# Quantised attention in 252 tiles of 128 rows, with ScalarE reciprocals and GpSimd quotients

## The edit

The attention's tiles become full. The 12 heads of two sequences are packed as three blocks of 8 units of 16 rows; q is spread over a zero-padded matrix of 128 x 2688 columns for each block (GpSimd fills it with a mask), so that one product over all 128 partitions gives a tile of 128 rows of scores, whatever heads they belong to. 12 blocks of 21 tiles are 252 tiles, 63 groups of four. The loops over rounds are unrolled, the buffers deepened (`e` 4, `pw` 3, `up`, `whole`, `r`, `pT` 2). In the attention's loop `whole` and `pw` go from VectorE to GpSimd, all distances to ScalarE; ScalarE makes 1/e by `Ln` and one `Exp` over four tiles, and GpSimd multiplies it by the row sum and rounds, tile by tile. v is the stationary side of the last product, and the output arrives transposed, so the output projection needs no transposes. The residual's passes are spread over ScalarE, GpSimd and VectorE, one sequence at a time. In the range of the scores VectorE's passes are the same, on 63 groups.

```diff
 def scores_range(nc, m, q):
+                    first, second = kint[:, c, 0:KP], kint[:, c, T - KP:T]
+                    pool.tensor_tensor(pairs[:, c % 2, 0, :], first, second, ALU.add).then_inc(s["pair"], 1)
+                    pool.tensor_tensor(pairs[:, c % 2, 1, :], first, second, ALU.subtract).then_inc(s["pair"], 1)
+                    for i in range(UH):
+                        pool.tensor_scalar(qpad[:, c, T * i:T * i + T], i8[:, c % 2, 0, :], qy[:, 5:6], q["mask"][:, i:i + 1],
+                                           ALU.add, ALU.mult).then_inc(s["pad"], 1)
...
 def attention_output(nc, m, q):
-                        dve.tensor_scalar(whole[:, :, :], up[:, :, :], qa[0:TP, 12:13], qa[0:TP, 11:12],
-                                          ALU.min, ALU.mult).then_inc(s["whole"], 1)
...
-                        dve.tensor_scalar(pw[:, :, :].bitcast(U16), whole[:, :, :], qa[0:TP, 18:19], qa[0:TP, 19:20],
-                                          ALU.mult, ALU.add).then_inc(s["pw"], 1)
...
-                        act.activation(e[:, g % 2, :, :], e[:, g % 2, :, :], ACT.Ln).then_inc(s["ln"], 1)
-                        act.activation(lsum[:, g % 2, :], ssum[:, g % 2, :], ACT.Ln).then_inc(s["ln"], 1)
...
-                        for hh in range(4):
-                            ins = act.activation(sm[:, g % 2, hh, :], e[:, g % 2, hh, :], ACT.Exp, scale=-1.0,
-                                                 bias=lsum[:, g % 2, hh:hh + 1])
...
+                for g in range(N + 3):
+                    if g < N:
+                        exponential(g)
+                    if g + 2 < N:
+                        halvings(g + 2)
+                    if 2 <= g < N + 2:
+                        turned(g - 2, 0)
+                        turned(g - 2, 1)
+                    if 1 <= g < N + 1:
+                        lifted_quotient(g - 1)
+                    if g + 2 < N:
+                        remainder(g + 2)
+                    if 1 <= g < N + 1:
+                        quotient_power(g - 1)
...
+                def whole_halvings(g):
+                    pool.wait_ge(s["up"], g + 1)
+                    if g >= 2:
+                        pool.wait_ge(s["r"], g - 1)
+                        pool.wait_ge(s["pw"], g - 1)
+                    pool.tensor_scalar(whole[:, g % 2, :, :], up[:, g % 2, :, :], qa[:, 12:13], qa[:, 11:12],
+                                       ALU.min, ALU.mult).then_inc(s["whole"], 1)
+
+                def power(g):
+                    pool.wait_ge(s["r"], g + 1)
+                    if g >= 3:
+                        pool.wait_ge(s["e"], g - 2)
+                    pool.tensor_scalar(pw[:, g % 3, :, :].bitcast(U16), whole[:, g % 2, :, :], qa[:, 18:19],
+                                       qa[:, 19:20], ALU.mult, ALU.add).then_inc(s["pw"], 1)
+
+                def quotient(g):
+                    pool.wait_ge(s["inv"], g + 1)
+                    if g >= 2:
+                        pool.wait_ge(s["sf"], g - 1)
+                    for hh in range(4):
+                        ins = pool.tensor_scalar(sm[:, g % 2, hh, :], e[:, g % 4, hh, :], ssum[:, g % 4, hh:hh + 1], None,
+                                                 ALU.mult)
+                    ins.then_inc(s["u"], 1)
...
+                for g in range(N + 1):
+                    if g >= 1:
+                        quotient(g - 1)
+                    if g + 2 < N:
+                        whole_halvings(g + 2)
+                        power(g + 2)
...
+                    act.activation(e[:, g % 4, :, :], e[:, g % 4, :, :], ACT.Ln).then_inc(s["ln"], 1)
+                    act.wait_ge(s["ln"], g + 1)
+                    act.activation(e[:, g % 4, :, :], e[:, g % 4, :, :], ACT.Exp, scale=-1.0).then_inc(s["inv"], 1)
...
+                for g in range(N):
+                    if g + 1 < N:
+                        square(g + 1)
+                    if g + 3 < N:
+                        distances(g + 3)
+                    quotient(g)
...
+                                mm = pe.matmul(o, q["v_all"][:, NT * b + t, head, :], pT[:, g % 2, NT * hh + t, first:last],
```

More of the change, by code:

```diff
@@ L48 @@
 KP = (T + 1) // 2
+UH = 8
+BLOCKS = 3 * B // 2
+RT = 21
+ROWS = 128 * RT
+RTILES = BLOCKS * RT
+GROUPS = RTILES // 4
 E1 = 3
@@ L1304, in quantize_turn @@
     pe.wait_ge(ident_ready, 3)
-    for o in range(8):
+    for o in range(6):
         pe.wait_ge(s["w"], o + 1)
@@ L1309, in quantize_turn @@
                          ident[0:H2, 0:H2]).then_inc(s["tr"], 1)
+    for o in range(6, 8):
+        pe.wait_ge(s["w"], o + 1)
+        pe.transpose(P[:, o, 0:H2], w[:, o, 0:128], ident[0:H2, 0:H2]).then_inc(s["tr"], 1)
+        for half in range(2):
+            pe.matmul(P[64 * half:64 * half + 64, o, H2:C], w[:, o, 128:C], ident[0:H2, 0:H2],
+                      start=True, stop=True).then_inc(s["tr"], 1)
 def quantize_store(act, P, z):
     s, q = z["s"], z["q"]
-    act.wait_ge(s["z"], 1)
-    for o in range(8):
+    for o in range(6):
         act.wait_ge(s["tr"], 2 * o + 2)
@@ L1361, in project_qkv @@
         s = stage(nc, ctx, "pq", "one xn xtr xT dve mm y v vmm")
-        fac = sb("p_fac", [TP, UN * NT, 2])
         xn = sb("p_xn", [TP, 2, NT, C])
[L1364 to L1438, removed]
@@ new lines, in _ @@
+                dve.memset(xT[H2:H2 + 1, :, :, :], 1.0).then_inc(s["one"], 1)
+                step(dve.memset(ext[:, :], 0.0))
+                step(dve.tensor_reduce(q["mask"][:, :], m["ident"][:, :].rearrange("p (i d) -> p i d", d=D1), AX.X, ALU.max))
+                step.wait()
+                for u in range(2):
+                    normed_tiles(dve, m, s, 0, u, B, lnp, xn)
+                for u in range(B):
+                    at = NT * u
+                    dve.wait_ge(s["vmm"], 2 * u + 1)
+                    dve.tensor_copy(yv[:, at:at + 2, :], P[0:TP, 2, 0:2 * C].rearrange("p (t c) -> p t c", t=2)
+                                    ).then_inc(s["v"], 1)
+                    dve.wait_ge(s["vmm"], 2 * u + 2)
+                    dve.tensor_copy(yv[:, at + 2, :], P[0:TP, 3, 0:C]).then_inc(s["v"], 1)
+                    if u + 2 < B:
+                        normed_tiles(dve, m, s, 0, u + 2, B, lnp, xn)
+                    dve.wait_ge(s["v"], 2 * u + 2)
+                    extrema(yv[:, at:at + NT, :], TP, u)
+                    if u % 2:
+                        pair = u // 2
+                        dve.wait_ge(s["y"], 6 * pair + 6)
+                        extrema(yq[:, 3 * pair:3 * pair + 3, :, :].rearrange("p c k t -> p (c k) t"), 128, B + pair)
@@ new lines, in _, with features, evacuate @@
+                step.wait()
+            @block.gpsimd
+            def _(pool):
+                pool.memset(q["v_all"][:, :, :, :], 0.0).then_inc(s["one"], 1)
+                pool.memset(q["qpad"][:, :, UH * T:ROWS], 0.0).then_inc(s["one"], 1)
+                pool.wait_ge(s["one"], 3)
+            @block.scalar
+            def _(act):
+                def features(u):
+                    for k in range(2):
+                        act.wait_ge(s["xtr"], 6 * u + 5 + k)
+                        act.activation(xT[0:H2, u % 3, k, :], P[0:H2, k, 0:T], ACT.Copy).then_inc(s["xT"], 1)
+                def evacuate(n):
+                    pair, part = divmod(n, 6)
+                    act.wait_ge(s["mm"], n + 1)
+                    act.activation(yq[:, 3 * pair + part // 2, part % 2, :], P[:, 4 + n % 4, 0:T],
+                                   ACT.Copy).then_inc(s["y"], 1)
+                features(0)
+                for u in range(B):
+                    first = 6 * (u // 2) + 2 * (u % 2)
+                    evacuate(first)
+                    if u + 1 < B:
+                        features(u + 1)
+                    for n in range(first + 1, first + (4 if u % 2 else 2)):
+                        evacuate(n)
@@ new lines, in _, with bank, projected @@
+            @block.tensor
+            def _(pe):
+                def bank(n):
+                    if n >= 4:
+                        pe.wait_ge(s["y"], n - 3)
+                    return 4 + n % 4
+                def projected(o, u, at, width, k):
+                    rows = H2 + 1 if k == 0 else H2
+                    return pe.matmul(o, q["wqkT"][0:rows, k, at:at + width], xT[0:rows, u % 3, k, :],
+                                     start=(k == 0), stop=(k == 1))
+                pe.wait_ge(s["one"], 1)
+                turn_tiles(pe, m, s, 0, xn)
+                for u in range(B):
+                    if u + 1 < B:
+                        turn_tiles(pe, m, s, u + 1, xn)
+                    pe.wait_ge(s["xT"], 2 * u + 2)
+                    if u >= 1:
+                        pe.wait_ge(s["v"], 2 * u)
+                    for t in range(NT):
+                        o, cut = P[0:TP, 2 + t // 2, C * (t % 2):C * (t % 2) + C], slice(TP * t, TP * t + TP)
+                        pe.matmul(o, xT[:, u % 3, 0, cut], q["wvT"][:, 0, :], start=True, stop=False)
```

(159 more changed lines are left out.)

706 lines of the change are left out of this document (265 added, 441 removed).

## The computation

```python
y = x @ fq_weight(w_qkv).T + b_qkv           # x: 8 x 333 x 192
y, _ = fq_act(y)                             # 8 bits, one scale for the whole tensor
q, k, v = y split into 12 heads of 16
attn, s = fq_act((q @ k.T) * 16 ** -0.5)     # 333 x 333 for each sequence and head
attn = int_log_softmax(attn, s)              # below
o, _ = fq_act(attn @ v)
o, _ = fq_act(o @ fq_weight(w_proj).T + b_proj)

def int_log_softmax(x, scale):
    x_int = x / scale;  x_int -= max of the row
    x0_int = floor(-0.6931 / scale);  x_int = maximum(x_int, 30 * x0_int)
    n = floor(x_int / x0_int);  r = x_int - x0_int * n
    z = r * (r + b_int) + c_int
    exp_int = clip(floor(z * exp2(30 - n)), 0)
    sm = round(sum of the row(exp_int) / exp_int)
    return 2 ** -(log2 of sm, rounded), or 0 where that is 16 or more
```

## Baseline

| | |
|---|---|
| time, median of 3 runs (lowest to highest) | 1595.46 us (1593.94 to 1595.78) |
| the profiled execution's own time, and its span | 1597.65 us, 1595.7 us |
| busy in the span: PE, PEld, VectorE (DVE), ScalarE (ACT), GpSimd (POOL) | 925.3, 639.1, 952.9, 717.0, 98.7 us |
| VectorE passes of a group: `up` L1691, `whole` L1704, `pw` L1715 | 620, 615, 618 ns |
| VectorE `sf` L1734 and L1740; `pT` L1749, two in a group | 495 and 493 ns; 497 ns each |
| ScalarE, a group: square L1810, `Ln` L1815 | 1,406 and 1,298 ns |
| granted TensorE clock, 692 to 1430 us | 0.50 |

### Its profile

The page is one execution under the profiler, slowest core; times in us unless marked ns, Lnnn a source line. Parts: engine busy times, 40 slices in busy tenths (PEclk is TensorE's granted clock), DMA queues, the critical chain, the costliest instruction groups (busy, mean ns, idle before and its releaser), DMA issues. The chain is left out here.

```text
span 1595.7 us, 20191 instructions
## 1 busy us (share of the span) xinstructions
PE 925.3 (58%) x6380; PEld 639.1 (40%) x6380; DVE 952.9 (60%) x3040; ACT 717.0 (45%) x1264; POOL 98.7 (6%) x140
## 2 busy tenths in 40 slices
PE   2395787999998777712212444442444443315978
PEld 1253556663443465501101333342333342314866
DVE  6333433330111166669978999996999997762121
ACT  1002121220000013367737999996999994101322
POOL 6600000001211100011100000000000000000000
PEclk9557987556989868955555555555555555555989
DMA  8104000004999100000000000000000000004330
GB/s 285 44 1 178 1 0 0 1 1 184 413 414 412 72 1 0 0 1 1 1 1 1 1 1 1 1 1 2 1 1 1 1 1 1 1 0 109 100 78 23
DMA packets 32628, 92.99 MB, mean 58 GB/s; under 512 B 5955, under 2 KB 18301, under 8 KB 28430
## 3 DMA queue, kind: packets, MB, share of 16 engines
q1 hardware_dynamic: 22142, 60.70, 10.9%
q10 hardware_dynamic: 6800, 29.49, 4.6%
q0 software_dynamic: 3584, 1.56, 0.5%
HBM read 89.29 MB, written 2.05 MB: 57 GB/s over the span
## 5 line engine op out<-in xcount | busy, mean ns | idle before, releaser
L1620 PE MATMUL psum<-qk_int 32*111 32x333 f16 x288 | 38.4, 516 | 277.8 <-DVE w L1699 149.3
L1722 DVE SCALAR_TENSOR_TENSOR e<-e,qa,pw 111x333 f32<-111x333 f32 x288 | 145.1, 557 | 3.6 <-ACT e L1810 3.6
L1802 ACT ACTIVATE w<-psum,shc,qa 111x333 uint16<-111x333 f32 x252 | 137.3, 618 | 14.4 <-PE psum L1620 14.4
L1821 ACT ACTIVATE sm<-e,lsum 111x333 uint16<-111x333 f32 x288 | 141.3, 563 | 2.3
L1620 PEld LDWEIGHTS psum<-qk_int 32*111 32x111 f16 x288 | 14.5, 163 | 289.9 <-issue 259.9
L1810 ACT ACTIVATE e<-r,qa 111x1332 f32<-111x1332 uint16 x72 | 101.2, 1406 | 11.8 <-DVE r L1711 11.8
L1541 PE MATMUL psum<-k_pairs,qk_all 32*111 32x334 f16 x288 | 38.1, 514 | 114.7 <-DVE smin L1526 81.4
L1855 PE MATMUL psum<-ident,sf 111*111 111x111 f16 x864 | 97.4, 302 | 9.2 <-DVE sf L1740 9.2
L1869 PE MATMUL psum<-v_int,pT 111*111 111x16 f16 x864 | 92.8, 243 | 16.5 <-DVE pT L1749 16.5
L1869 PEld LDWEIGHTS psum<-v_int,pT 111*111 111x111 f16 x864 | 86.0, 209 | 36.2 <-DVE pT L1749 18.2
L1815 ACT ACTIVATE e<-e 111x1332 f32<-111x1332 f32 x72 | 93.4, 1298 | 0.0
(11 more groups left out here) (336 smaller groups left out, 2175.3 us busy)
## 6 DMA issues: line engine op xcount, KB each, us to landing
w1a<-in_w SPq DMA_DIRECT2D x20, 1152.0 KB, 13.1
w2a<-in_w ACTq DMA_DIRECT2D x16, 1152.0 KB, 18.0
w1c<-in_w SPq DMA_DIRECT2D x12, 1152.0 KB, 10.7
w2c<-in_w ACTq DMA_DIRECT2D x9, 1152.0 KB, 21.0
r_w<-in_W SPq DMA_DIRECT2D x16, 576.0 KB
w2a<-in_w SPq DMA_DIRECT2D x4, 1152.0 KB, 23.4
w2c<-in_w SPq DMA_DIRECT2D x3, 1152.0 KB, 12.2
out<-r_out SPq DMA_DIRECT2D x8, 249.8 KB
```

The source lines that it names most:

```text
L1722: ins = dve.scalar_tensor_tensor(out=e[:, g % 2, hh, :], in0=e[:, g % 2, hh, :], scalar=qa[0:TP, 16:17], in1=pw[:, hh, :], op0=ALU.add, op ...
L1802: ins = act.activation(w[:, g % 2, hh, :], P[0:TP, hh, 0:T], ACT.Identity, bias=shc[:, 4 * g + hh:4 * g + hh + 1], scale=qa[0:TP, 4:5])
L1821: ins = act.activation(sm[:, g % 2, hh, :], e[:, g % 2, hh, :], ACT.Exp, scale=-1.0, bias=lsum[:, g % 2, hh:hh + 1])
```

## Forecast, written ahead of the run

It took GpSimd's and VectorE's SBUF passes, excluding each other, to bound the attention loop: 4.7 + 4.6 = 9.3 us a group, 586 us for 63 groups. Sum: 1595 + 100 - 50 = 1645 us, between 1470 and 1745.

## Timing with the edit

The edit cost 17.5% of the run time.

The change made the kernel slower: 1877.49 us, the median of 10 runs (1858.67 to 1893.31), against 1595.62 us for the kernel before in 10 runs beside it (1575.09 to 1598.6). The ratio is 1.1745, with a 95% interval of 1.1691 to 1.1799; it leaves out the slowest of the ten runs after, which lay in a slower state. The profiled execution took 1884.87 us, with a span of 1883.1 us.

What follows compares the result with a forecast made beforehand.

Steps and rivals of the forecast that it cites:

- That the kernel would become slower: Whole kernel: predicted 1645 us; slower at chance 0.60, within 0.2% at 0.03, faster by over 0.2% at 0.37.
- ScalarE's new sum: Attention loop: ScalarE loses four Exp passes of 0.56 us, gets one of about 1.3 and all distances; about 6.2 us a group.
- the price of a GpSimd pass: Attention loop: three times 1,332 elements a group on GpSimd at an estimated 1.15 ns for one input, 4.6 us a group.
- a pure write: GpSimd pass in the earlier profile used for the price estimate: 128 elements written in 205 ns.
- a two-input pass: GpSimd pass in the earlier profile used for the price estimate: 2.1 ns an element.
- the other half of the sum: Attention loop: VectorE's 4.7 us a group from SBUF to SBUF, added to GpSimd's 4.6 if they exclude each other, 9.3 us.
- The order `whole`, wait, `pw`, quotient on GpSimd: Attention loop: waiting for `r` adds VectorE's 0.84 us to GpSimd's chain, which alone would stay below ScalarE.
- The way to the other side: Attention loop: GpSimd and VectorE run side by side, ScalarE's 6.2 us set the pace, 63 groups take 390 us; kernel about 1450.
- The 50 us around the loop: Outside the attention loop: range stage 142 to about 126 us, output stages 94 to about 65, a little from the projection.
- the exclusion question: Attention loop: whether GpSimd's and VectorE's SBUF passes exclude each other (9.3 us a group) or run side by side (6.2).

## Afterwards

### Why the prediction was wrong

The main cause: in the attention's loop GpSimd's own passes take 12.05 us a group (5.20 for `whole`, 1.89 for `pw`, 4 x 1.24 for the quotient), and with 0.99 us of waiting for VectorE's `r` its closed round is 13.03 us, where the loop before took 6.75 with VectorE and ScalarE both full. 63 rounds take 821 us for 486. They are that long because of the operations chosen: with VectorE idle, minimum-and-multiply took 4.85 us for 1,332 elements and a lone multiplication 1.13 us for 333, while multiply-and-add took 1.45 and 0.62. With all three passes as multiply-and-add (the minimum left out) the kernel took 1578.76 us instead of 1877.49; with `whole` alone back on VectorE 1599.81; with nothing of the loop on GpSimd 1465.5, against 1595.62 before the change.

Point by point:

- That VectorE and ScalarE set the loop before, busy for 468 and 458 of its 486 us: right. ScalarE's new sum, 6.2 us a group, came out too: its passes were busy for 383 us in 63 groups, 6.1 each.
- That the kernel would become slower: right, but not by the way forecast. At the price put on it GpSimd's round, 4.6 us and `r`, would have stayed below ScalarE's 6.2, and the kernel would have become faster; only the addition of VectorE's work made the forecast slower, and that addition did not hold. Two errors in opposite directions left the direction right, which is luck.
- The step that failed is the price of a GpSimd pass, put at 1.15 ns an element, 4.6 us a group, said to lie between a pure write and a two-input pass. It does not lie there as written: a write of 128 elements in 205 ns is 1.6 ns an element, and a lower bound below 1.15 needs the fixed part of the write taken off, which the prediction does not do. Measured were 3.9 ns for `whole`, 1.4 for `pw` and 3.7 for the quotient. I had taken the number of inputs to set the price; two of the three passes cost more for each element than the two-input pass did (2.1), and only the multiply-and-add pass is near my figure. The 7.45 us that were missing, times 63, are 469 us, twice the error of 232, since the other half of the sum was too large.
- That other half: I added VectorE's 4.7 us from SBUF to GpSimd's passes, as if the two excluded each other, 9.3 us in all. They do hinder each other: with VectorE beside it an exponential of 0.57 us took 4.24 behind a GpSimd pass, and in the loop its mean was 855 ns, where without GpSimd in the loop it was 561. But VectorE has time to wait in a round of 13 us. GpSimd's passes lose only the difference between 12.05 us in the loop and 10.84 with VectorE idle (4.85 + 1.45 + 4 x 1.13), 1.2 us a group or 77 us in all; of VectorE's own work only the 0.99 us around `r` stands in the round.
- The order `whole`, wait, `pw`, quotient on GpSimd, said to add VectorE's `r` to its chain: right, 0.99 us for the 0.84 forecast.
- The way to the other side, ScalarE's 6.2 us a group as the pace and a kernel at about 1450: reached by no run with the change's division of work. With GpSimd out of the loop, and ScalarE back at four Exp passes, ScalarE set 6.65 us a group and the kernel took 1465.5.
- The 50 us around the loop: the stages gave 40 (projection 29, range 4.5, output projection 12, and 6 lost behind it). The sum was near, the places were not: the projection, which I had called a little, gave most. The range stage gave 4.5 of 16. What is missing are waits: VectorE stands for 0.37 us in every second group until ScalarE's `score_gap` is there, 31 times and 11.4 us in all, and before the change it did so only once, at the start; why ScalarE comes later, no run tested. The 6 us behind the output projection stand where GpSimd took 2.28 us for each of eight subtract-and-multiply passes, which no run tested either.
- The range, 1470 to 1745, was built from the two ends of the exclusion question and not from the spread of GpSimd's price. Even the 2.1 ns of the two-input pass, taken as an upper bound, would have given 8.4 us a group and not 12.

### What to carry to other kernels

Before work goes to GpSimd, time the exact instruction there, pair of operations included: one pass of 1,332 elements took 1.45, 3.65 or 4.85 us by its operations alone, and an addition behind a lone multiplication of 333 elements cut it from 1.13 to 0.62 us with VectorE idle, and from 1.24 to 0.89 in the loop, where what was added was zero. A round that goes through GpSimd twice, with another engine between and nothing put into that gap, has the sum of GpSimd's passes and that wait as its period, however idle the others become; an order that fills the gap was not run. And part the change: without GpSimd in the loop the rebuild was worth 7.5%, and three moved passes hid it, one of them for the larger part.

### What the runs showed of the hardware

A GpSimd pass of one tensor input had a price by its operations, not by its types. From 333 to 1,332 elements multiply-and-add went from 622 to 1,445 ns, 0.82 ns an element, and a lone multiplication from 1,134 to 3,649 ns, 2.5 ns an element. Minimum-and-multiply took 4,852 ns for 1,332 elements. In the range stage eight add-and-multiply passes of 333 elements took 4.85 us, 0.61 each, near the multiply-and-add of that size; the subtract-and-multiply passes of the residual took 2.28 us for 576 elements.

The Trainium skill's page "GPSIMD Engine Reference", section "3.1 Elementwise — side-by-side cycle accounting", gives about one cycle of a 1.2 GHz clock per element for bodies of up to two operations and calls the rest bound by instruction slots. The trace agrees with that for multiply-and-add (0.82 ns) and disagrees for a lone multiplication, which took three times as long, and for minimum-and-multiply; the measurement decides.

A VectorE pass with two inputs in SBUF, and a one-input pass on 16-bit numbers, that started 0.3 us behind a GpSimd pass ended within half a microsecond of that pass's end (4.24 us for 0.57, 3.84 for 0.63), while GpSimd lost 0.1 to 0.2 us. The Trainium skill's page "SBUF — State Buffer", section "Who interferes with whom", says that a VectorE instruction with two inputs in SBUF contends with a GpSimd instruction that reads SBUF, and that between a VectorE instruction in a two-port mode and GpSimd whichever issues first holds the shared ports for the whole instruction. The trace agrees for these passes, to within half a microsecond of the GpSimd pass's end; the next case shows the other side.

It can also be GpSimd that pays. In the loop a VectorE pass (`sf`, 0.52 us) that began 0.04 us behind `whole` ran at its own length, and `whole` took 5.22 us; `pw`, with exponentials beside it, took 1.96. In the first group, with VectorE idle, the same two took less:

```profile
810.38 4.86 POOL L1796 TENSOR_SCALAR whole<-up,qa 128x1332 uint16<-128x1332 uint16 x1 [15.00 <-issue]
816.23 1.46 POOL L1803 TENSOR_SCALAR pw<-whole,qa 128x1332 uint16<-128x1332 uint16 x1 [0.99 <-DVE r L1717]
```

TensorE was granted 0.50 of its clock, the lower of its two levels (1.2 GHz), in the attention's windows of the kernel before, of the one after and of the one without GpSimd in the loop, so the clock is no part of the difference.
